# Sixteen expert weight units are rounded in attention through on-chip places, and the dense weights are scaled on Vector

### What does this kernel compute?

```python
# one batch row: x is [2048, 1024]
h = layernorm(x)
Q = h @ Wq + bq                          # K = V = Q
x = x + softmax(Q @ Q.T / 32) @ Q
h = layernorm(x)
scores = sigmoid(h @ gate_w.T)           # 32 experts
_, ids = top_k(scores + e_bias, 4)
w = take(scores, ids); w = w / sum(w)
combine = zeros(T, 32).at[t, ids].add(w)
g = h @ w1[e]; u = h @ w3[e]             # [1024, 768] each
a = silu(g) * u * combine[:, e]
x = x + sum_e a @ w2[e]
```

### Which lines change?

`CONV` grows from ten units to sixteen: the four that go to `wr` first, and every seventh from 17 to 94 in place of every twelfth from 20 to 80. A unit is no longer rounded from DRAM to DRAM. It is cast into one of the last three persistent places (4, 5, 6), which hold no weights yet, and stored from there to `wcd`; both go out on GpSimd's queue, one or two steps for each of the first 14 attention tiles. Units 4, 5 and 6 themselves are loaded after the last stores out of their places. Loads of rounded units are described in pieces of 2048 elements. Two operations of each routing group on `t_c` move from GpSimd to Vector, and the waits for them go.

```diff
--- before.py
+++ after.py
@@ -34,7 +34,9 @@
 RING = NP_UNITS + NR_UNITS
 XR = 4
 
-CONV = tuple(range(NP_UNITS, RING)) + tuple(range(20, 3 * E, 12))[:6]
+
+NS_UNITS = 3
+CONV = tuple(range(NP_UNITS, RING)) + tuple(range(17, 3 * E, 7))
 PIECE = 1024
 NPC = UNIT // PIECE
 MAGIC = 1597463007.0
@@ -171,10 +173,10 @@
         ptr = st.enter_context(nc.psum_tensor("ptr", [128, 1024], F32))
         pav = st.enter_context(nc.psum_tensor("pav", [128, 1024], F32))
 
-        names = ["T", "S", "V", "G", "dV", "dC", "dI", "dB", "dW0", "dW1", "dMI", "dSC", "dML", "dY", "dG0", "dG1"]
+        names = ["T", "S", "V", "G", "dC", "dI", "dB", "dW0", "dW1", "dMI", "dSC", "dML", "dY", "dG0", "dG1"]
         names += [f"dX{i}" for i in range(XR)] + [f"dO{i}" for i in range(XR)]
         names += ["dN0", "dN1"] + [f"dU{i}" for i in range(RING)]
-        names += [f"dH{k}" for k in range(len(CONV))]
+        names += [f"dH{k}" for k in range(len(CONV))] + [f"dV{i}" for i in range(NS_UNITS)]
         sems = {n: st.enter_context(nc.semaphore(n)) for n in names}
 
         bounds = {}
@@ -244,24 +246,52 @@
             s -= NP_UNITS
             return wr[:, s * UNIT + off:s * UNIT + off + n]
 
-        def convert_unit(k, *waits):
-
-            e_i, i = divmod(CONV[k], 3)
-            p.d(lambda e: e.dma_start(out=wcd[k, :, :].rearrange("p (c n) -> p c n", n=PIECE),
-                                      in_=wsrc[i][e_i, :, :, :].rearrange("c p n -> p c n")),
-                "dV", *waits, eng="gpsimd")
+        def cast_unit(u, s, *waits):
+
+            e_i, i = divmod(u, 3)
+            return p.d(lambda e: e.dma_start(
+                out=unit_ap(s, 0, UNIT).rearrange("p (c n) -> p c n", n=PIECE),
+                in_=wsrc[i][e_i, :, :, :].rearrange("c p n -> p c n")),
+                       f"dU{s}", *waits, eng="gpsimd")
 
         def load_unit(u, *waits):
             if u in CONV:
                 k = CONV.index(u)
-                u_tok[u] = p.d(lambda e: e.dma_start(out=unit_ap(u, 0, UNIT), in_=wcd[k, :, :]),
-                               f"dH{k}", p.cnt("dV"), *waits)
+                u_tok[u] = p.d(lambda e: e.dma_start(
+                    out=unit_ap(u, 0, UNIT).rearrange("p (c n) -> p c n", n=2 * PIECE),
+                    in_=wcd[k, :, :].rearrange("p (c n) -> p c n", n=2 * PIECE)),
+                               f"dH{k}", cs_tok[k], *waits)
                 return
-            e_i, i = divmod(u, 3)
-            u_tok[u] = p.d(lambda e: e.dma_start(
-                out=unit_ap(u, 0, UNIT).rearrange("p (c n) -> p c n", n=PIECE),
-                in_=wsrc[i][e_i, :, :, :].rearrange("c p n -> p c n")),
-                           f"dU{u % RING}", *waits, eng="gpsimd")
+            u_tok[u] = cast_unit(u, u % RING, *waits)
+
+        cl_tok = {}
+        cs_tok = {}
+        steps = [0]
+
+        def conv_place(k):
+            return NP_UNITS - NS_UNITS + k % NS_UNITS
+
+        def conv_load(k, *waits):
+            cl_tok[k] = cast_unit(CONV[k], conv_place(k), cs_tok.get(k - NS_UNITS), *waits)
+
+        def conv_store(k):
+            cs_tok[k] = p.d(lambda e: e.dma_start(
+                out=wcd[k, :, :].rearrange("p (c n) -> p c n", n=2 * PIECE),
+                in_=unit_ap(conv_place(k), 0, UNIT).rearrange("p (c n) -> p c n", n=2 * PIECE)),
+                f"dV{k % NS_UNITS}", cl_tok[k], eng="gpsimd")
+
+        def conv_step():
+
+            k = steps[0]
+            steps[0] += 1
+            if k < len(CONV):
+                conv_store(k)
+            k += NS_UNITS - 1
+            if NS_UNITS <= k < len(CONV):
+                conv_load(k)
+            elif len(CONV) <= k < len(CONV) + NS_UNITS:
+                u = conv_place(k)
+                load_unit(u, cs_tok[k - NS_UNITS])
 
 
         def bn(j, slot, *waits):
@@ -405,9 +435,8 @@
             if j >= 1:
                 a_tq(j - 1)
         a_tq(NT - 1)
-        for u in range((NT - XR + 2) // 3, NP_UNITS):
-            load_unit(u, q_tok[NT - 4])
-        convert_unit(0, q_tok[NT - 1])
+        for k in range(NS_UNITS):
+            conv_load(k, q_tok[NT - 4])
         tc_all, t_mi = routing_constants(ln_tok[NT - XR - 1])
         pha_v = p.cnt("V")
         pha_s = p.cnt("S")
@@ -549,7 +578,6 @@
         pos_tok = {}
         pe_tok = {}
         wt_tok = {}
-        tc_tok = {}
         rstd_tok = {}
         z_tok = []
 
@@ -602,8 +630,7 @@
             mo = (g % 2) * 3 * E
             m_tok = p.v(lambda e: e.tensor_reduce(
                 t_m[:, mo + E:mo + (1 + n) * E].rearrange("p (s e) -> p s e", s=n),
-                oh.rearrange("p s k e -> p s e k"), AX.X, ALU.add), pos_tok.get(g - 2),
-                tc_tok.get(g - 2))
+                oh.rearrange("p s k e -> p s e k"), AX.X, ALU.add), pos_tok.get(g - 2))
             pending.append((g, m_tok))
 
         def route_places_mm():
@@ -647,15 +674,14 @@
 
             def bk(ap):
                 return free_ap(ap[:, 0:1], [[E, n], [0, KTOP], [1, E]])
-            v_sc = p.v(lambda e: e.tensor_scalar(
-                rt(R_SC, n * E), rt(R_T, n * E), 0.5, 0.5, ALU.mult, ALU.add),
-                tc_tok.get(g - 1))
+            p.v(lambda e: e.tensor_scalar(
+                rt(R_SC, n * E), rt(R_T, n * E), 0.5, 0.5, ALU.mult, ALU.add))
             p.v(lambda e: e.tensor_tensor(op, oh, bk(rt(R_SC, n * E)), ALU.mult))
             p.v(lambda e: e.tensor_reduce(
                 w4.rearrange("p (a o) -> p a o", o=1), opr, AX.X, ALU.add))
             p.v(lambda e: e.tensor_reduce(
                 den.rearrange("p (s o) -> p s o", o=1), w4s, AX.X, ALU.add))
-            v_den = p.v(lambda e: e.reciprocal(den, den))
+            p.v(lambda e: e.reciprocal(den, den))
             p.v(lambda e: e.tensor_tensor(
                 free_ap(tokw[:, 1:2], [[8, n], [2, KTOP]]), w4s,
                 free_ap(den[:, 0:1], [[1, n], [0, KTOP]]), ALU.mult))
@@ -683,11 +709,11 @@
                 t_m[:, mo:mo + (1 + n) * E].rearrange("p (s e) -> p e s", s=1 + n),
                 AX.X, ALU.add), pos_tok.get(g - 1))
             cw = t_c[:, j0 * E:(j0 + n) * E].rearrange("p (s e) -> p s e", s=n)
-            p.g(lambda e: e.tensor_tensor(
+            p.v(lambda e: e.tensor_tensor(
                 t_c[:, j0 * E:(j0 + n) * E], rt(R_SC, n * E), t_m[:, mo + E:mo + (1 + n) * E],
-                ALU.mult), v_sc)
-            tc_tok[g] = p.g(lambda e: e.tensor_tensor(
-                cw, cw, free_ap(den[:, 0:1], [[1, n], [0, E]]), ALU.mult), v_den)
+                ALU.mult))
+            p.v(lambda e: e.tensor_tensor(
+                cw, cw, free_ap(den[:, 0:1], [[1, n], [0, E]]), ALU.mult))
 
         x_free = {}
         pending = []
@@ -705,8 +731,9 @@
                 x_half(j - 2, 1)
             if j < NT:
                 softmax(j)
-            if j + 1 < len(CONV):
-                convert_unit(j + 1, s_tok[(j, 0)])
+            if j < NT - 2:
+                for _ in range(1 + (j % 2)):
+                    conv_step()
             for g in here:
                 router(g)
                 last = g == len(GROUPS) - 1
```

### Where does the old version spend its time?

One profiled execution on the slowest core, in us unless ns is written; L12 is line 12 of the kernel. 1 busy time (PEld: TensorE's weight loads), 2 busy tenths in 40 slices (PEclk: granted clock), 3 DMA queues, 4 the chain that ended last, 5 costly groups with the idle time before them and its releaser, 6 DMA issues.

```text
span 1687.6 us, 20536 instructions; the slowest of 8 cores (1646.2 to 1687.6 us)
## 1 busy us (share of the span) xinstructions
PE 1253.8 (74%) x7210; PEld 709.6 (42%) x7210; DVE 393.9 (23%) x846; ACT 435.6 (26%) x623; POOL 402.0 (24%) x377
## 2 busy tenths in 40 slices
PE   3989899888637966666866696676759766677797
PEld 1545455555324533333433353343435433344453
DVE  3624444444431111111111121111111111111121
ACT  3743323333212211211312121121212211122231
POOL 0000222211132222221422222242222222233222
PEclk8999989888867977988988798888879888888898
DMA  7999999611052999999999999999999999999953
GB/s 168 216 189 129 143 127 138 123 54 63 38 175 55 167 167 193 166 163 188 167 166 169 183 163 174 184 171 167 171 180 167 172 175 185 172 166 168 168 107 57
DMA packets 109222, 257.18 MB, mean 152 GB/s; under 512 B 11352, under 2 KB 11736, under 8 KB 107584
## 3 DMA queue, kind: packets, MB, share of 16 engines
q0 software_dynamic: 96512, 209.69, 81.0%
q1 hardware_dynamic: 12464, 46.14, 9.3%
q10 hardware_dynamic: 144, 0.03, 0.0%
HBM read 364.94 MB, written 68.19 MB: 257 GB/s over the span
## 4 chain that ended last, share of the span: by engine, by line
DMA 50%; PE 28%; issue 5%; DVE 5%; POOL 5%; ACT 3%; another core or an unknown queue 2%; POOLq 1%; DVEq 0%; ACTq 0%; SPq 0%
DMA out<-yb,t_meta 36%; DMA xg<-xnd,t_meta 11%; PE pss L807 8%; PE pav L489 6%; PE pav L838 4%; PE pss L449 4%; POOL out L862 3%; PE ptr L540 3%; PE ptr L320 2%; PE pss L367 1%; DMA wq<-wqd 1%; ACT xn L565 1%; DMA xb<-xd 1%; POOL xg L776 1%
## 5 line engine op out<-in xcount | busy, mean ns | idle before, releaser
L807 PE MATMUL pss<-xgt,wp 128*128 128x384 bf16 x2016 | 339.4, 328 | 1.4 <-ACT xgt L794 1.4
L320 PE MATMUL ptr<-c_idb,xg 128*128 128x128 bf16 x768 | 81.9, 284 | 324.8 <-DMA xg<-xnd,t_meta 308.4
L807 PEld LDWEIGHTS pss<-xgt,wp 128*128 128x128 bf16 x2016 | 198.2, 98 | 135.9 <-issue 4.8
L862 POOL DMA_INDIRECT out<-yb,t_meta x96 | 147.4, 1536 | 285.6 <-DMA out<-yb,t_meta 208.9
L320 PEld LDWEIGHTS ptr<-c_idb,xg 128*128 128x128 bf16 x768 | 68.4, 129 | 341.9 <-issue 341.5
L821 DVE TENSOR_TENSOR at<-sil,pss 128x384 bf16<-128x384 bf16 x192 | 106.5, 555 | 452.2 <-PE pss L807 452.2
L847 DVE TENSOR_SCALAR yb<-pav,t_meta 128x512 f32<-128x512 f32 x96 | 72.1, 751 | 547.6 <-PE pav L838 542.7
L794 ACT COPY xgt<-ptr 128x1024 bf16<-128x1024 bf16 x96 | 97.3, 1013 | 373.9 <-PE ptr L320 364.8
L818 ACT ACTIVATE sil<-pss 128x384 bf16<-128x384 f32 x192 | 94.5, 492 | 358.4 <-PE pss L807 358.4
L838 PE MATMUL pav<-wp,at 128*128 128x512 bf16 x756 | 179.6, 398 | 0.1
L807 PE MATMUL pss<-xgt,wr 128*128 128x384 bf16 x1056 | 178.8, 326 | 0.0
(11 more groups left out here) (100 smaller groups left out, 781.9 us busy)
## 6 DMA issues: line engine op xcount, KB each, us to landing
wp<-w1d POOLq DMA_DIRECT2D x21, 1536.0 KB, 35.1
wp<-w3d POOLq DMA_DIRECT2D x21, 1536.0 KB, 27.6
wp<-w2d POOLq DMA_DIRECT2D x17, 1536.0 KB, 26.4
xb<-xd SPq DMA_DIRECT2D x32, 512.0 KB, 9.4
wr<-w1d POOLq DMA_DIRECT2D x10, 1536.0 KB, 40.7
wr<-w3d POOLq DMA_DIRECT2D x9, 1536.0 KB, 37.5
wr<-w2d POOLq DMA_DIRECT2D x8, 1536.0 KB, 31.7
wcd<-w2d POOLq DMA_DIRECT2D x7, 1536.0 KB
```

Source lines behind the costliest of these rows:

```text
L320: ins = e.transpose(dst[:, k * 128:(k + 1) * 128], src_of(k), ident)
L807: ins = e.matmul(pss[:, bnk * 512:bnk * 512 + CAP], unit_ap(u, c * ID + ic * 128, 128), xgt[:, xo + c * CAP:xo + (c + 1) * CAP], start=(c ...
L862: return e.indirect_dma_start(out=outd[:, :], out_offset=bass.IndirectOffsetOnAxis(ap=t_meta[0:n, 2 * c:2 * c + 1], axis=0), in_=yb[0:n, y ...
```

### How fast was the old version?

| | |
|---|---|
| time, median of 3 | 1684.54 us (1679.66 to 1687.63) |
| profiled execution | 1689.26 us, span of its slowest core 1687.6 us |
| spans of the 8 cores | 1646.2 to 1687.6 us |
| TensorE busy | 1253.8 us (74%) |
| Vector, Scalar, GpSimd busy | 393.9, 435.6, 402.0 us |
| mean granted TensorE clock, this core | 0.866 |
| moved by the core's DMA engines | 257.18 MB, 209.69 MB of it on the software queue |
| the chain that ended last | DMA 50%, TensorE 28% of the span |

### Did it help?

The kernel now needs 1.2% less time.

With the change the kernel takes 1668.68 us (median of 10) against 1689.24 us before (median of 10): the ratio is 0.988, with a 95% interval of 0.985 to 0.991. The ten times after lie between 1663.17 and 1693.97 us; the two longest, 1690.29 and 1693.97, are executions in which one half of the chip's cores was slower, and the ratio leaves them out. The profiled execution of the kernel after took 1663.17 us, the fastest of its ten, and its slowest core's span is 1661.7 us.

What follows compares the result with a forecast made beforehand. Transfers were taken to bound the expert stage, TensorE attention. Six more rounded units at 5.3 us save 32 us, taken as 27, with added rounding hidden in attention: from 1684.54 to 1658 us, range 1638 to 1682.

Steps and rivals of the forecast that it cites:

- 26.5 us: Whole kernel: the forecast fall, from the 1684.54 us known of the kernel before to 1658 us.
- a rounded unit is cheaper: Weight streaming: 9.9 us for a unit rounded on the way, 4.6 already rounded, so 5.3 us saved a unit.
- feared the reverse: Software queue: gathers and scatters may cost more per byte than assumed; half the saving would be 16 us, 27 taken.
- all of the saving lies on the path: Expert stage: all six added rounded units shorten the path that sets the end, 32 us, taken as 27.
- the additional rounding fits into attention: Attention: 81 us more rounding fits a 138 us transfer gap between 300 and 500 us; attention keeps its length.
- late stores would hold up the hand-over: Hand-over to experts: late loads and stores delay last list writes and first gathers, 35 us, about 1695 us; slower 0.07.
- the dense weights on Vector cost little: Routing: combine weights on Vector add under 5 us of small operations beside TensorE, under 1 us at the tail.

### Why was the prediction right, and where its 26.5 us were too many?

**The main cause.** The time fell from 1689.24 to 1668.68 us because, by the packets of the two traces, twelve of the weight units streamed in the expert stage arrive already rounded where six did. A unit that the transfer rounds takes 10.8 us of the 16 DMA engines (768 packets of 226 ns), a rounded one 4.8 us (128 packets of 598 ns): 6.0 us less, 36 us for six. The transfers set the pace of the expert stage before and after (share 1.04 and 1.05 from 900 to 1100 us), so what they save ahead of the last gather that TensorE waits for shortens it. From the first gather to the first transpose of expert 29, where that last wait ends, the packets of a mean core took 1109.0 us of the 16 engines before and 1085.2 after, 23.9 us less, and the stretch itself went from 1079.3 to 1059.4 us, 19.9 us less. This is a reading of two traces, with the packets' prices agreeing with the stage's length; no kernel that changes the count alone was measured. Two other explanations are weak by the same traces: TensorE's busy time on the slowest core fell by 5.6 us only (1253.8 to 1248.2), and the stretch ahead of the first gather, where the places and the move to Vector act, gave 3.7 us of the mean core's 23.4.

**That a rounded unit is cheaper, and by how much.** The forecast took 5.3 us a unit, from one rate for all of the software queue (6.3 us per MB). The packets give 6.0, so the sign was right and the size 0.7 us too small. The rate mixed two things: rounding transfers cost 6.9 us per MB (10.8 us for 1.57 MB), while gathers and scatters cost less, about 4.8 us per MB (4096 bytes in 314 ns, on 16 engines). The forecast had feared the reverse, and lowered its saving for it.

The Trainium skill says why the two kinds of load sit on different queues ("DMA: Bandwidth & Descriptors", section "SWDGE vs HWDGE vs iDMA"): a cast during a DMA can only be issued from GpSimd's software path. The trace agrees: each of the 73,728 rounding packets is on queue 0, and the loads of rounded units are on Sync's queue 1. It gives no price for the cast, so the numbers above are this case's alone.

**That all of the saving lies on the path.** This is the step that failed, in size. The forecast counted six units, all on the path that sets the end: 32 us, taken down to 27. The last wait for a transfer on that path is the one for the rows of expert 29, the third last. The last three experts load no weights and take the same 87.8 us in both kernels, TensorE and small transfers alone setting them. So only what the queue saves ahead of that gather counts, and the packets put this at 23.9 us and not 36 (near five times 6.0 less the sixth's 5.0, as shown below).

The chain that ended last, in order of time (start us, us, what), of the kernel before on its slowest core:

```profile
1558.15 30.78 DMA xg<-xnd,t_meta
1588.93 0.14 issue
1589.07 1.03 PE ptr L320 x8
...
1600.88 15.60 PE pss L807 x96
```

and of the kernel after:

```profile
1523.87 37.42 DMA xg<-xnd,t_meta
1561.29 0.14 issue
1561.42 1.03 PE ptr L350 x8
...
1574.07 15.60 PE pss L834 x96
```

In both, TensorE waits for expert 29's rows; on these two cores they come 30.8 us after the last of their three gathers was issued before and 37.4 us after the change. From the gather's landing on both chains are alike, with 15.60 us for an expert's w1 and w3. By the packet records, what makes the wait longer is the sixth of the additional rounded units itself, w3 of expert 31, the last but one that is loaded. Its load in the timelines of the same two cores, of the kernel before:

```profile
1563.49 0.90 POOL L261 DMA_DIRECT2D wp<-w3d  x1 [4.33 <-PE pav L838]
```

and of the kernel after:

```profile
1529.92 0.32 SPq L260 DMA_DIRECT2D wp<-wcd  x1
```

Before, it stood behind the gather in the same queue: on a mean core 1.4 units' worth of rounding packets started only after expert 29's first transpose, against 0.5 in the kernel after. There they run beneath TensorE's last work and hold nothing up. After, its 128 packets come by Sync's queue while the gather is still on its way. On a mean core the wait, from the end of the last gather's issue to the first transpose, grew from 32.3 to 37.5 us, 5.2 more. In it the rounding packets took the same (24.1 and 24.6 us of the 16 engines), the gathers and scatters the same (9.5 and 9.5), and the one thing new are these 128 packets, 5.0 us. So five of the six units shorten the stream ahead of the last wait, and the sixth lengthens that wait by about its own price. The same shows in expert 28's turn, 45.1 us from its first w1 matmul to that of expert 29, against 39.8.

The end of the last rounding transfer moved by more than the kernel's end did: 29.4 us earlier from the first gather, with 9.7 us coming back behind it (80.7 us before, 90.4 after). Before, it ended 7.1 us after expert 29's first w1 matmul; after, 2.7 us before it. Of the expert stage, 19.7 us were saved, 3.3 for each of the six units and 3.9 for each of the five ahead of the last gather. That this is less than the 6.0 us of the packets is in part open: of the 23.9 us of packet time saved up to expert 29's first transpose, 19.9 came out as time.

The middle of the stage gives the same sign, with a wide margin. Between the first scatters of successive experts the mean core took 150.5 us for four experts before (11 rounding loads and a rounded one, experts 8 to 24) and 257.3 us for seven after (18 and 3, experts 8 to 22). The two together give 38.9 us for an expert with three rounding loads and 4.9 us less for each rounded one. With other experts as start and end the same sum gives between 2 and 7 us for each, since the turns of single experts run from 31 to 46 us in both kernels.

**That the additional rounding fits into attention.** It did, though it was priced too low. The forecast had 14.5 us for a unit through a place; the packets give 11.1 for the rounding and 5.3 for the store, 16.4 together, more than the 15.0 us of a rounding from DRAM to DRAM (forecast 15.1). Sixteen and ten of them are 262 and 150 us, 112 more instead of the 81 forecast. The forecast's room for it was 138 us, and neither TensorE nor the first gather was held up: the last rounding transfer before the experts ended at 441 us after and at 322 before, 46.7 us ahead of the first gather (forecast: some 50), and TensorE kept 88 to 90 of 100 us between 200 and 400 us under full transfers. So the places are not what saves transfer time. Whether the ten or sixteen units had to leave the DRAM-to-DRAM way at all is open, since the kernel with sixteen of those was not measured.

**That late stores would hold up the hand-over.** That was the way named for a slower kernel, with 35 us and a time of about 1695 us (35 more and 27 less than 1684.5 is 1692.5, so that time was 2.5 us too high by its own terms). Its first half took place: GpSimd now waits in attention, as the waits of the kernel after from 105 to 500 us show (engine line waited for: us, times, longest).

```profile
POOL wp L252 <- DMA wcd<-wp: 95.4, 15, 12.5
POOL wcd L278 <- DMA wp<-w2d: 69.1, 5, 21.3
...
POOL wcd L278 <- DMA wp<-w1d: 50.4, 4, 17.4
POOL wcd L278 <- DMA wp<-w3d: 46.3, 5, 20.8
```

These are 261 us in which GpSimd stands still for a load or a store of a place, and the writes of the routing lists queue up behind. Three groups of eight writes stand close together in the timeline of GpSimd after (start us, us, engine line), two of them with no gap between (the 8th and 9th below are the first group's last and the next one's first):

```profile
424.47 0.83 POOL L252 DMA_DIRECT2D wp<-w3d  x1 [12.51 <-DMA wcd<-wp]
425.57 1.04 POOL L700 DMA_INDIRECT mtd<-t_tok,t_addr  x1 [0.27 <-issue]
...
434.39 0.97 POOL L700 DMA_INDIRECT mtd<-t_tok,t_addr  x1 [0.27 <-issue]
435.63 0.97 POOL L700 DMA_INDIRECT mtd<-t_tok,t_addr  x1 [0.27 <-issue]
...
456.99 0.97 POOL L700 DMA_INDIRECT mtd<-t_tok,t_addr  x1 [11.47 <-DVE t_c L712]
```

The last load into a place is issued at 424 us, GpSimd writes the 16 entries that had waited, and from 457 us on it waits for Vector again, as it did before the change. The first gather comes 3.7 us earlier on a mean core, not 35 later. What gives the 3.7 us is open: it is 8.8 us on the cores 0 to 3 (502.7 to 493.9) and 1.3 us the other way on the cores 4 to 7 (480.3 to 481.7).

**That the dense weights on Vector cost little.** Vector has 18 more operations and is busy 396.6 us instead of 393.9; that is under the 5 us forecast. The waits of Vector for GpSimd and of GpSimd for the scores went with it. With GpSimd halted for loads and stores of places, up to 21.3 us at a time, those waits could have reached the routing; this is argued and was not tried.

### What carries over to other kernels?

Where transfers set the pace, price each kind by its own packets (here 10.8 us for a unit rounded on the way, 4.8 for the same bytes already rounded) and not by the rate of a mixed queue. Then look at which of the cheaper transfers stand ahead of the last wait on the path: here five of six did, and the sixth, moved to another queue, lengthened that wait by 5 us. Packet time saved is not yet time saved: of the 36 us by the packets' prices 23.9 fell ahead of the last wait and 19.9 came out. Work put into idle transfer time may be priced 30 us too low and cost nothing, as long as it lands ahead of the hand-over.

### What the traces showed of the hardware

A rounding transfer from DRAM to DRAM took 313 ns for a packet that writes 2048 bytes, and 225 to 232 ns into the chip. A plain load of 12288 bytes took about 600 ns, so six times the bytes in 2.7 times the time. The pieces of 2048 elements in which the change describes its loads and stores do not appear in the records: 128 packets of 12288 bytes to a unit before and after. The granted TensorE clock of the slowest core's span is 0.866 before and 0.868 after (0.868 and 0.872 in the mean of the cores). In the kernel after a load on Sync's queue, issued 6 us after expert 29's gather on the slowest core, was not held back by the full software queue as the gather was: on the eight cores its packets started 7 to 10 us after the gather's issue and the last of them 15 to 19 us after it, while TensorE got the gather's rows 36 to 40 us after it.
